# Identity matmuls into an unread bank at eight places of a four-layer kernel, one Trainium2 core

### What was edited?

A helper multiplies the 128 x 128 identity by four copies of itself side by side, 512 columns, into a PSUM bank, a given number of times. It is called at eight places in TensorE's program: at the end of `begin` (5), `peer` (3) and `skills` (2), at the start of `peer` (1) and `lora` (1), before the down projection of `quant_ffn` (13), before the last two logits of `tail`'s loop (1 each; `i >= NPAIR` holds in two of the turns that have logits), and between `spread_offsets` and the first `turn_slots` of `tail` (4). In `quant_ffn` a wait for six kept folds is added ahead, since the bank was the sixth fold's. Nothing reads what is written.

```
+def keep_running(pe, g, bank, times):
+    for _ in range(times):
+        pe.matmul(bank, g.ident[:], g.ident[:].unsqueeze(1).to_broadcast([P, BLK // P, P]), start=True, stop=True)
...
             fold(NBLK - 1, 1)
             mean(NBLK - 1)
+            keep_running(pe, g, ps_u[0][:], 5)
...
+            keep_running(pe, g, ps_t[:], 1)
             scores(0, 0)
...
             mm.then_inc(o_ready, 1)
+            keep_running(pe, g, ps_h[0][:].rearrange("p r n -> p (r n)"), 3)
...
+            keep_running(pe, g, ps_a[:, 0, :], 1)
             for b in range(B):
                 lift(b)
...
             down(len(plan) - 1)
+            keep_running(pe, g, ps_g[0][:], 2)
...
             pe.wait_ge(kept, n_down)
+            pe.wait_ge(w_kept, 6)
+            keep_running(pe, g, ps_w[2][:].rearrange("p c d -> p (c d)"), 13)
             for q in range(NBLK):
                 pe.wait_ge(vstep, marks["o", 3 * q + 2])
...
+                    if i >= NPAIR:
+                        keep_running(pe, g, ps_n[0][:].rearrange("p t d -> p (t d)"), 1)
                     logits(i - 2)
...
             spread_offsets()
+            keep_running(pe, g, ps_t[1][:].rearrange("p c n -> p (c n)"), 4)
             turn_slots(0)
```

### What did one profiled run look like?

How to read it: one execution, slowest core, us unless ns; L and a number is a source line. 1 busy time by engine, 2 the same in 40 slices (tenths; PEclk the granted TensorE clock), 3 DMA queues, 4 the chain that set the end, 5 groups by cost and what they waited for, 6 DMA issues and landing times. The chain is left out here.

```text
span 1647.1 us, 26699 instructions
## 1 busy us (share of the span) xinstructions
PE 1490.4 (90%) x10586; PEld 915.4 (56%) x10586; DVE 1073.6 (65%) x3225; ACT 449.2 (27%) x695; POOL 463.6 (28%) x392
## 2 busy tenths in 40 slices
PE   7988789999999998899989689899998999699872
PEld 3437578888888886444334234344443458343861
DVE  1639889686868645589787577634773398513735
ACT  2333111111111100233333233311112477612442
POOL 0001322322323502356665576500000000000363
PEclk9999899999999999999999999999999999899975
DMA  9910000000000013575656665520141027000235
GB/s 357 233 16 1 2 2 8 2 9 2 9 2 9 4 34 128 178 251 171 182 171 222 237 185 170 156 115 0 51 153 64 12 76 242 16 7 1 78 126 104
DMA packets 86992, 155.92 MB, mean 95 GB/s; under 512 B 42076, under 2 KB 56533, under 8 KB 84309
## 3 DMA queue, kind: packets, MB, share of 16 engines
q1 hardware_dynamic: 64852, 82.91, 15.3%
q0 software_dynamic: 22016, 71.32, 14.6%
HBM read 141.62 MB, written 16.78 MB: 96 GB/s over the span
## 5 line engine op out<-in xcount | busy, mean ns | idle before, releaser
L514 PE MATMUL peer_ps_h<-all_x,layer_down 128*128 128x256 f32 x768 | 179.8, 388 | 0.0
L650 POOL TENSOR_TENSOR peer_bm<-peer_bm,peer_slots 128x512 f32<-128x512 f32 x36 | 109.1, 3030 | 244.7 <-DVE peer_bm L746 244.7
L514 PEld LDWEIGHTS peer_ps_h<-all_x,layer_down 128*128 128x128 f32 x768 | 144.1, 192 | 21.7 <-issue 2.2
L553 PE MATMUL peer_ps_o<-peer_hg,layer_up 128*128 128x256 f32 x640 | 142.3, 380 | 0.6 <-DVE peer_hg L778 0.6
L1425 PE MATMUL skills_acc<-skills_hid,skills_w 128*128 128x512 f32 x256 | 122.2, 601 | 14.3 <-DVE skills_hid L1158 10.2
L595 ACT ACTIVATE peer_hg<-peer_ps_h 128x512 f32<-128x512 f32 x96 | 57.3, 597 | 274.0 <-PE peer_ps_h L514 274.0
L553 PEld LDWEIGHTS peer_ps_o<-peer_hg,layer_up 128*128 128x128 f32 x640 | 120.5, 190 | 20.6 <-issue 3.3
L1480 PE MATMUL skills_ps_g<-all_x,skills_w 128*128 128x512 f32 x256 | 124.4, 609 | 5.8 <-issue 5.7
L1480 PE MATMUL skills_ps_u<-all_x,skills_w 128*128 128x512 f32 x256 | 121.6, 597 | 3.0 <-DVE skills_hid L1158 3.0
L810 POOL DMA_INDIRECT layer_w<-expert_rows,all_route x88 | 87.5, 994 | 58.5 <-issue 26.4
L810 POOL DMA_INDIRECT layer_qw<-expert_rows,all_route x88 | 87.4, 993 | 55.0 <-issue 24.7
(11 more groups left out here) (441 smaller groups left out, 2594.8 us busy)
## 6 DMA issues: line engine op xcount, KB each, us to landing
four_ring<-in_l_w SPq DMA_DIRECT2D x8, 1024.0 KB, 4.9
quant_w<-in_l_w SPq DMA_DIRECT2D x32, 256.0 KB, 4.6
all_early<-in_l_w SPq DMA_DIRECT2D x26, 256.0 KB, 3.7
four_skill<-in_skills SPq DMA_DIRECT2D x2, 3072.0 KB, 11.4
skills_w<-in_skills SPq DMA_DIRECT2D x2, 3072.0 KB
layer_down<-in_down SPq DMA_DIRECT2D x1, 4096.0 KB, 25.5
layer_up<-in_up SPq DMA_DIRECT2D x1, 4096.0 KB, 35.1
expert_rows<-in_up SPq DMA_DIRECT2D x1, 4096.0 KB, 41.1
```

The costliest lines, as they stand in the source:

```text
L514: mm = pe.matmul(ps_h[group % 2][:, r, :], down[:, c, j * P:(j + 1) * P], g.x[:, c, bass.ds(i * PB, PB)], start=(c == 0), stop=(c == C - 1))
L553: mm = pe.matmul(ps_o[:, c, :], up[:, j, c * P:(c + 1) * P], hg[half][:, j, :], start=(j == 0), stop=(j == NJ - 1))
L650: pool.tensor_tensor(bm[c % RING][:], bm[c % RING][:], slots[half][:, 2, c * PAIRS:(c + 1) * PAIRS].unsqueeze(2).to_broadcast([P, PAIRS, WJ]),
```

### What were the times without the change?

| | |
|---|---|
| median of three runs | 1645.28 us |
| profiled execution, its own time | 1648.83 us |
| its span, from the first to the last instruction | 1647.1 us |
| TensorE busy (matmuls) | 1490.4 us, 90% |
| TensorE weight loads | 915.4 us, 56% |
| VectorE busy | 1073.6 us, 65% |
| ScalarE busy | 449.2 us, 27% |
| GpSimdE busy | 463.6 us, 28% |
| mean granted TensorE clock | 0.953 |

### What happened to the run time?

Run time stayed within half a per cent, down by 0.36%.

The changed kernel takes 1640.14 us (median of seven runs, 1638.10 to 1643.76) against 1645.75 for the kernel before, run beside it (seven runs, 1643.95 to 1649.84): a ratio of 0.9964 with a 95% interval of 0.9952 to 0.9976, so 5.9 us less by the ratio, 3.9 to 7.9 by its interval. The forecast was 1637.8, 7.5 us less.

What follows compares the result with a forecast made beforehand. TensorE, busy 90% of the span, mostly sets the stages, running at half clock after waits. Terms 1.3 + 2.1 + 1.2 + 2.0 + 0.2 + 0.7 = 7.5 us, off the median 1645.28: 1637.8, range 1633.0 to 1643.5.

Steps and rivals of the forecast that it cites:

- begin to peer: Five matmuls at begin's end, one at peer's head: first scores at full clock, on the path, 1.3 us gained (0.7 to 1.6).
- peer to lora: Three matmuls at peer's end, one at lora's head: half of 4.78 us less 0.3 for delay, 2.1 gained (2.0 to 2.4).
- skills to quant: Two matmuls at skills' end: quant's projections faster if the clock stays up across twelve transposes, 1.2 us gained (0 to 2.2).
- The scale: Thirteen matmuls before quant_ffn's down projection fit the wait, at most 0.1 us late; 2.0 us gained (1.9 to 2.0).
- last routing: One matmul before each of tail's last two logits: 0.2 us gained (-0.6 to 1.5).
- before the slots: Four matmuls before tail's slots begin low, end 0.7 to 1.5 us late, 1.7 faster behind; 0.7 gained (-0.8 to 1.7).
- one of the signs that the prediction itself named: At any stage: a head that gets faster while the stage's end doesn't move would make the prediction wrong.
- the forecast's own list: Granted clock 1.00 at the heads of peer, lora, quant's projections and quant's down projection, where it was 0.50.
- transposes hold nothing: Rival at quant's head: transposes don't hold the clock, the place gives 0, sum 6.3 us, 1639.0; chance 0.17.
- the doubt in the text: At the last routing: the clock may fall anyway between the two matmuls, the second then ending 0.6 us late.
- The rival of the slower side: Everywhere: multiplying the identity into an unread bank doesn't hold the clock, added work runs low; 1658.7 at most, chance 0.04.
- Short idleness: Rival at stage heads: remaining idleness of 0.9 to 1.9 us still lowers the clock; only quantisation gains, 1643.8, chance 0.13.

Runs made afterwards that it cites:

- The halves: Two runs against the kernel before: only the calls of begin, peer, lora and skills kept, ratio 0.9987; only those of quantisation, routing and slots kept, 0.9983.
- a bridge behind the transposes: The changed kernel plus two added matmuls between quant_ffn's first transposes and its projections; ratio 0.9963 against the kernel before.
- the run with zeros: The changed kernel plus matmuls with zeros as weights, added to the running sum, in three TensorE waits inside skills; ratio 0.9967 against the kernel before.
- the run of the ends alone: The changed kernel without quantisation's 13 and their wait, the routing's and the slots' calls; ratio 0.9987 against the kernel before.
- after: The changed kernel itself, with all eight places, against the kernel before; median 1640.14 us, ratio 0.9964.
- the bridge and six: The changed kernel plus two matmuls behind quant_ffn's first transposes, with six instead of thirteen before the down projection; ratio 0.9967 against the kernel before.
- twenty-six: The changed kernel plus two matmuls behind quant_ffn's first transposes, with 26 instead of thirteen before the down projection; ratio 1.0005 against the kernel before.
- attend: The changed kernel plus three added matmuls at attend's end and one at tail's head; ratio 0.9958 against the kernel before.

### Why the prediction came out as it did

The sign and the range held, and so did the mechanism at most heads of stages: the clock stayed up and the work there ran faster. The forecast lies 2.3 us below the median. The sum of 7.5 us is within the interval of the ratio (3.9 to 7.9), 1.9 above the difference of the medians (5.6). Part of that closeness is luck, since the terms at the first two heads came out at 2.2 us each, 1.0 above the forecast together, and little of them is found farther on. The terms, measured on the stretch of each place over all traces (gains against the mean of the traces without the call):

| place | predicted | measured | traces with, and without |
|---|---|---|---|
| begin to peer | 1.3 (0.7 to 1.6) | 2.2 at the first scores; 0.2 at the stage's end, +- 0.5 | 4.64 in twelve; 6.06 and 7.60 |
| peer to lora | 2.1 (2.0 to 2.4) | 2.2 at the logits; 0.6 at quant, +- 1.2 | eleven; three |
| skills to quant | 1.2 (0 to 2.2) | 0.2 in four, 1.9 in two: 0.8 | 43.13 and 41.44; 43.59 and 43.13 |
| the scale | 2.0 (1.9 to 2.0) | 2.0 | 15.77; 17.81 and 17.70 |
| last routing | 0.2 (-0.6 to 1.5) | -0.3, scatter 1 | tail's entry to the load, ten; two |
| before the slots | 0.7 (-0.8 to 1.7) | 1.6 in eight, 0 in three: 1.1 | load to second expert, eleven; three |

At the places themselves that is 2.2 + 2.2 + 0.8 + 2.0 - 0.3 + 1.1 = 8.0 us; with what is left of the first two farther on, 0.2 + 0.6 + 0.8 + 2.0 - 0.3 + 1.1 = 4.4 us, against 5.9 by the ratio (3.9 to 7.9). The halves say the same: of the early calls' 4.6 us 2.1 were measured, of the late ones' 2.9 2.8.

- **Where it failed: begin to peer.** The step read VectorE's wait of 6.65 us for the first scores and concluded that the gain "lands on the path". The first MAX8 did come 2.2 us earlier, but at the next scores, 85 us on, the traces with and without the calls overlap, and at the end of peer 0.2 us are left. TensorE's clock falls again in between, in every trace, and VectorE waits for TensorE again. What exactly takes the lead away is not shown, and only two traces are without the calls. A stage whose head gets faster while its end doesn't move is one of the signs that the prediction itself named as making it wrong.
- **Also failed: skills to quant.** The step put the clock's fate to an open question and took 1.2 between 0 and 2.2; the forecast's own list said that quant's projections would stand at 1.00, and they stand at 0.57. The rival "transposes hold nothing" named the place rightly: the two matmuls ahead hold the clock in two traces of six, with a bridge behind the transposes in five of five, with plain matmuls for transposes in the one trial. By the Trainium skill (TensorE: Matmul & The Clock Gate, Part 4: PE-mode transpose), a transpose doesn't count as activity as a matmul does; the 41.47 us with matmuls against 43.13 agree. That is not proof, since the bridge and the plain matmuls also shorten the idleness of 2.04 us (to 0.32 and 0.69), and two of six held without either: with the transposes and 3.3 us of idleness it went either way.
- **Peer to lora: right in its place, perhaps too large at the end.** The 0.3 us of a delayed barrier didn't come. The logits gain 2.2 us, but what follows is skills, which waits for the gather at least where the run with zeros looked. As at peer, the prediction read VectorE's next wait and followed the path no further; whether skills keeps the gain is within its scatter of 1.8 us.
- **The scale** went as worked out: start, 0.86 us each, end within 0.1 us of VectorE's third block, and six matmuls lose what thirteen give. This gain reaches the end of its stage: from quant's first transpose to `attend` it is 208.5 us in the run of the ends alone and 206.5 in after, and 207.6 with the bridge and six against 204.8 with the bridge and thirteen.
- **Before the slots**: the four began low, as predicted. In eight traces the slots' transposes came 0.3 us late, less than the 0.7 to 1.5 worked out; in three (six, twenty-six, attend) the four ran low nearly to their end and it was 1.9, towards the lower bound; there the clock rose 5.4 to 5.6 us after the four began, not within 5. The 1.7 us behind them came as worked out.
- **The last routing**: nothing, as the doubt in the text had it; in after, the two added matmuls take 1.02 and 1.92 us, so the clock fell between them.
- **The rival of the slower side** fell: the added work with a repeated block held the clock ahead of peer and lora and throughout the thirteen. The price of work in the way, 0.86 us each, is borne out by the trace with twenty-six. Short idleness, the other rival, fell too: 1.8 us ahead of peer and 1.78 ahead of the thirteen did no harm.

The profiled execution of before also held a stall that the change has nothing to do with. In lora, VectorE stood still at the choice of the six additions:

```profile
670.11 0.21 DVE L993 CAST lora_gif<-lora_gi 128x96 f32<-128x96 uint32 x1 [2.01 <-remote]
```

From the logits to skills' first matmul it took 23.34 us there, and 21.15 in all thirteen other traces, also without lora's calls. Such a 2.2 us is as large as a term of the sum, and only repetition tells it apart. The prediction had not seen this stall; it carried its sum to the median of the runs because low stretches elsewhere might differ between executions.

### What carries over to other kernels?

Idle time ahead of dense matmuls can be filled with matmuls nobody reads, but they have to reach close to the work: six instead of thirteen lost all that thirteen gave. And follow the path to the end of the stage, not only to the next wait: at quant the gain arrived there whole, at peer it was gone, and in skills and in the last stage the clock could be held as well and nothing was seen of it in the time, with a gather and stores next in line. And where each gain is a thousandth of the span, judge it by its own stretch in many traces, not by one pair of spans.

### What did the runs show of the hardware?

- The same idle time has different ends in different executions of the same work: ahead of peer's scores 6.83 us of it cost 5.23 or 6.77 us of scores, ahead of quant's projections the same instructions stood at 43.13 or 41.44 us.
- Being busy did not bring the clock back while the sixteen MATMULs of eight rows (`spread_offsets`) ran. In after TensorE is busy throughout these two stretches, and the clock falls in the first and stays low in the second:

```profile
1562.54:1565.40 2.86, 2.86 (x9) 2.31 (x9) 2.45 (x17) 0.07 (x1) 0.96 (x1) 0.63 0.13 46
1565.40:1569.00 3.60, 3.60 (x10) 2.38 (x8) 0.78 (x4) 1.81 (x4) 2.85 (x3) 0.50 0.30 109
```

It falls 0.75 us after the first of the sixteen starts, so the small matmuls and the idle time ahead of them may have a part in the fall. The four before the slots, which follow at once, begin low in all eleven traces that have them; in after the clock rises 4.58 us after they start.
